# Second attention of a two-layer kernel: scores of four heads in one burst every second step, with one PSUM bank for the projections

**Profiler page.** How to read it: one execution, slowest core, us unless ns; L and a number is a source line. 1 busy time by engine, 2 the same in 40 slices (tenths; PEclk the granted TensorE clock), 3 DMA queues, 4 the chain that set the end, 5 groups by cost and what they waited for, 6 DMA issues and landing times. The chain is left out here.

```text
span 2604.6 us, 58863 instructions
## 1 busy us (share of the span) xinstructions
PE 2411.9 (93%) x19064; PEld 1888.8 (73%) x19064; DVE 1646.3 (63%) x5051; ACT 1318.1 (51%) x3330; POOL 762.2 (29%) x849
## 2 busy tenths in 40 slices
PE   5999999999999959978999999999953999999998
PEld 4777777777777749966777777777732788888887
DVE  3666666666666545535777777777755656666653
ACT  3455555554555525535777777777740323332331
POOL 0112112112112134004444444444401244324442
PEclk9999999999999969988999999999965999999999
DMA  5200100000000024420111101110010233323321
GB/s 149 69 15 16 52 15 16 20 15 16 20 15 16 9 53 122 140 70 26 31 31 31 31 24 31 30 31 30 24 62 16 65 81 81 74 73 81 81 33 17
DMA packets 115136, 118.24 MB, mean 45 GB/s; under 512 B 32660, under 2 KB 104188, under 8 KB 114940
## 3 DMA queue, kind: packets, MB, share of 16 engines
q1 hardware_dynamic: 76128, 93.81, 11.8%
q0 software_dynamic: 38912, 23.18, 4.9%
HBM read 90.51 MB, written 26.21 MB: 45 GB/s over the span
## 5 line engine op out<-in xcount | busy, mean ns | idle before, releaser
L2104 ACT ACTIVATE a_prob<-a_prob,a_low 100x361 f32<-100x361 f32 x512 | 301.2, 590 | 10.4 <-DVE a_low L2370 10.4
L2370 DVE CUSTOM_DVE_ANT_0 a_prob<-a_scores,a_mask 100x361 f32<-100x361 f32 x512 | 251.6, 528 | 54.5 <-PE a_scores L2256 31.7
L2272 PEld LDWEIGHTS a_pt<-ident,a_prob 100*121 100x121 f32 x1536 | 184.5, 186 | 138.5 <-issue 94.8
L2120 ACT ACTIVATE a_PT<-a_pt 121x600 f32<-121x600 f32 x256 | 172.1, 672 | 142.8 <-PE a_pt L2272 139.0
L1372 POOL DMA_INDIRECT out_x<-e_y,e_token_of x64 | 135.5, 2118 | 359.1 <-ACT e_y L1536 342.8
L2272 PE MATMUL a_pt<-ident,a_prob 100*121 100x100 f32 x1536 | 228.3, 285 | 1.6 <-ACT a_PT L2120 1.5
L2256 PE MATMUL a_scores<-a_KT,a_QT 32*100 32x361 f32 x1024 | 222.1, 508 | 5.4 <-POOL a_KT L1997 4.6
L423 ACT ACTIVATE a_prob<-a_prob,a_low 100x461 f32<-100x461 f32 x256 | 173.7, 678 | 95.0 <-DVE a_low L755 95.0
L1522 ACT ACTIVATE e_sg<-e_gate 128x500 f32<-128x500 f32 x128 | 75.4, 589 | 286.6 <-PE e_up L1453 269.6
L755 DVE CUSTOM_DVE_ANT_0 a_prob<-a_scores,a_mask 100x461 f32<-100x461 f32 x256 | 153.3, 637 | 103.7 <-PE a_scores L606 96.0
L1715 DVE TENSOR_TENSOR e_sg<-e_sg,e_up 128x500 f32<-128x500 f32 x128 | 86.4, 675 | 188.4 <-ACT e_sg L1522 187.9
(11 more groups left out here) (310 smaller groups left out, 6781.0 us busy)
## 6 DMA issues: line engine op xcount, KB each, us to landing
a_ctx_in<-in_ctx SPq DMA_DIRECT2D x64, 256.0 KB, 2.8
raw_up<-in_W SPq DMA_DIRECT2D x8, 1024.0 KB, 10.4
raw_down<-in_W SPq DMA_DIRECT2D x8, 1024.0 KB, 5.4
raw_up<-in_pre SPq DMA_DIRECT2D x8, 1024.0 KB, 5.0
raw_gate<-in_gate SPq DMA_DIRECT2D x8, 1024.0 KB, 7.9
raw_down<-in_post SPq DMA_DIRECT2D x8, 1024.0 KB, 12.6
a_ctx_in<-in_ctx SPq DMA_DIRECT2D x64, 105.0 KB, 2.5
disp<-zero SPq DMA_DIRECT2D x2, 2000.0 KB
```

The costliest lines, as they stand in the source:

```text
L2104: nc.scalar.activation(prob[:, k % 8, 0:SC], prob[:, k % 8, 0:SC], ACT.Exp, bias=low[:, k % 8:k % 8 + 1], scale=-1.0, accum_out=rsum[:, tu ...
L2120: nc.scalar.activation(PT[:, PT_SLOT[s], :, :], pt_ps[:KC1, :, 0:NC1 * S], ACT.Copy).then_inc(PT_ready, 1)
L2272: last = nc.tensor.transpose(pt_ps[:KC1, r, c * S:(c + 1) * S], prob[:, k % 8, c * KC1:(c + 1) * KC1], ident[:S, :S])
L2370: v.tensor_tensor_reduce(out=prob[:, k % 8, 0:SC], in0=scores_ps[SCORE_BANK[k]][:S, 0:SC], in1=mask[:, turn_of, :], scale=1.0, scalar=FLT_ ...
```

**Timings so far.**

| what | value |
|---|---|
| time, median of 3 | 2608.62 us (2606.13 to 2617.36) |
| the profiled execution: its own time, its span | 2606.43 us, 2604.6 us |
| TensorE matmul (PE) busy | 2411.9 us, 93% |
| TensorE weight load (PEld) busy | 1888.8 us, 73% |
| VectorE (DVE) busy | 1646.3 us, 63% |
| ScalarE (ACT) busy | 1318.1 us, 51% |
| GpSimd (POOL) busy | 762.2 us, 29% |
| exponential, 512 of them | 301.2 us, 590 ns each |
| minimum, 512 of them | 251.6 us, 528 ns each |
| copy of P^T, 256 of them | 172.1 us, 672 ns each |
| score instructions, 1024 of them | 222.1 us, 508 ns each |

**Computes.**

```python
x = x + _L1_xattn_ref(_layernorm(x), ctx, ctx, wq, bq, wk, bk, wv, bv, wo, bo, mask)

def _L1_xattn_ref(query, key, value, ...):          # H = 16, D = 16
    q = _rope((query @ wq.T + bq).reshape(b, ql, H, D))
    k = _rope((key @ wk.T + bk).reshape(b, sl, H, D))
    v = (value @ wv.T + bv).reshape(b, sl, H, D)
    mask = causal + key_padding                      # -1e9 where hidden
    scores = einsum('bqhd,bkhd->bhqk', q, k) / sqrt(D) + mask
    attn = softmax(scores)
    out = einsum('bhqk,bkhd->bqhd', attn, v).reshape(b, ql, E)
    return out @ wo.T + bo
```

**Modification.** The scores of four heads (two steps) are issued together, as the last work of every even step, into four banks instead of three. VectorE takes the minima of all four in the odd step that follows. The projections keep one bank ("front") in place of two, with the first two value tiles in its two halves; x and q move to the free end of the second P^T bank, so that their products come ahead of the transposes of steps 0 and 2 and are copied out behind the copy of P^T. In odd steps ScalarE copies P^T first and then takes both exponentials; in even steps the copy stays between the two. The values move from steps 5 and 6 to steps 4 and 7, and some of VectorE's small work to even steps.

```diff
@@ -1770,7 +1770,7 @@
...
         PT_SLOT = (3, 0, 1, 2, 4, 0, 1, 2)
-        SCORE_BANK = tuple(k % 3 for k in range(15)) + (1,)
+        BANKS = 4
         def place(k):
@@ -1778,12 +1778,6 @@
         def head_of(k):
...
             return 8 * m + 2 * j + o
-
-        def bank_before(k):
-            q = k - 1
-            while SCORE_BANK[q % H1] != SCORE_BANK[k]:
-                q -= 1
-            return q
         def three_terms(high, low, right_high, right_low):
@@ -1833,17 +1827,17 @@
...
-        scores_ps = [pb(f"scores{i}", [P, 512]) for i in range(3)]
+        scores_ps = [pb(f"scores{i}", [P, 512]) for i in range(BANKS)]
         pt_ps = pb("pt", [P, 2, 512])
-        front = [pb(f"front{i}", [P, 512]) for i in range(2)]
+        front = pb("front", [P, 512])
         tail_ps = pb("tail", [P, 512])
...
         logits_ps = tail_ps[:S, 480:480 + E]
-        xT_ps = front[0][:, 0:DC * S].rearrange("p (j s) -> p j s", j=DC)
-        q_ps = front[0][:, 0:DC * S]
+        q_ps = pt_ps[:, 1, NC1 * S:(NC1 + DC) * S]
+        xT_ps = q_ps.rearrange("p (j s) -> p j s", j=DC)
@@ -2056,7 +2050,7 @@
...
                     act.wait_ge(cT_done, DC * b + c + 1)
-                    nc.scalar.activation(ctxT_h[:, c, 0:SC], front[1][:, 0:SC], ACT.Copy).then_inc(c_high, 1)
+                    nc.scalar.activation(ctxT_h[:, c, 0:SC], front[:, 0:SC], ACT.Copy).then_inc(c_high, 1)
                 def q_evacuate(b):
@@ -2069,17 +2063,19 @@
...
                     act.wait_ge(k_done, DC * b + m + 1)
-                    nc.scalar.activation(Kb[:, m, :], front[1 - m][:, 0:SC], ACT.Identity, bias=bk[:, m:m + 1], scale=1.0).then_inc(Kb_ready, 1)
+                    nc.scalar.activation(Kb[:, m, :], front[:, 0:SC], ACT.Identity, bias=bk[:, m:m + 1], scale=1.0).then_inc(Kb_ready, 1)
                 def front_step(b, s):
-                    if s == 1:
-                        xT_evacuate(b)
-                        cT_evacuate(b, 0)
-                    if s == 2:
-                        cT_evacuate(b, 1)
-                        q_evacuate(b)
+                    if s in (1, 2):
+                        cT_evacuate(b, s - 1)
                     if s in (3, 4):
                         k_evacuate(b, s - 3)
+
+                def beside_pT(b, s):
+                    if s == 0:
+                        xT_evacuate(b)
+                    if s == 2:
+                        q_evacuate(b)
                 def rT_evacuate(b):
@@ -2125,8 +2121,13 @@
...
                             front_step(b + 1, s)
-                        exp_of_step(b, turn_of, s + 1, 0)
+                        if s % 2 == 0:
+                            exp_of_step(b, turn_of, s + 1, 0)
                         pT_evacuate(b, s)
+                        if is_within(b + 1):
+                            beside_pT(b + 1, s)
+                        if s % 2 == 1:
+                            exp_of_step(b, turn_of, s + 1, 0)
                         exp_of_step(b, turn_of, s + 1, 1)
@@ -2134,6 +2135,7 @@
...
                     front_step(0, s)
+                    beside_pT(0, s)
                 exp(0, 0, 0)
@@ -2147,7 +2149,7 @@
                 def x_transposes(b):
...
-                    wait(pe, V_ready, NC1 * (b - 1) + 2)
+                    wait(pe, Qb_ready, DC * b)
                     for c in range(DC):
@@ -2159,7 +2161,7 @@
...
                     for t, (k0, n) in enumerate(CTX_TILES):
-                        last = nc.tensor.transpose(front[1][:, k0:k0 + n], ctx_in[:n, t, c * P:(c + 1) * P], ident[:n, :n])
+                        last = nc.tensor.transpose(front[:, k0:k0 + n], ctx_in[:n, t, c * P:(c + 1) * P], ident[:n, :n])
                     last.then_inc(cT_done, 1)
                 def queries(b):
@@ -2172,42 +2174,47 @@
                 def keys(b, m):
...
                     if m == 1:
-                        pe.wait_ge(Qb_ready, DC * (b + 1))
+                        pe.wait_ge(Kb_ready, DC * b + 1)
                     ms = slice(m * P, (m + 1) * P)
...
                     for n, (w, x) in enumerate(terms):
-                        last = mm(front[1 - m][:, 0:SC1], w, x, start=(n == 0), stop=(n == len(terms) - 1))
+                        last = mm(front[:, 0:SC1], w, x, start=(n == 0), stop=(n == len(terms) - 1))
                     last.then_inc(k_done, 1)
                 def values(b, j):
-                    if j < 2:
-                        pe.wait_ge(Kb_ready, DC * b + j + 1)
-                    else:
-                        pe.wait_ge(V_ready, NC1 * b + 1)
+                    if j == 0:
+                        pe.wait_ge(Kb_ready, DC * b + DC)
+                    if j == 2:
+                        pe.wait_ge(V_ready, NC1 * b + 2)
                     js = slice(j * KC1, (j + 1) * KC1)
...
                     for n, (x, w) in enumerate(terms):
-                        last = mm(front[(j + 1) % 2][:KC1, 0:D], x, w, start=(n == 0), stop=(n == len(terms) - 1))
+                        last = mm(front[:KC1, (j % 2) * D:(j % 2 + 1) * D], x, w, start=(n == 0), stop=(n == len(terms) - 1))
                     last.then_inc(v_done, 1)
                 def front_step(b, s):
+                    if s in (0, 1):
+                        c_transposes(b, s)
+                    if s in (2, 3):
+                        keys(b, s - 2)
+                    if s == 4:
+                        values(b, 0)
+                        values(b, 1)
+                    if s == 7:
+                        values(b, 2)
+
+                def beside_transposes(b, s):
+
                     if s == 0:
-                        c_transposes(b, 0)
                         x_transposes(b)
                     if s == 1:
+                        pe.wait_ge(xT_ready, b + 1)
+                    if s == 2:
                         queries(b)
-                        c_transposes(b, 1)
-                    if s == 2:
-                        keys(b, 0)
                     if s == 3:
-                        keys(b, 1)
-                    if s == 5:
-                        values(b, 0)
-                        values(b, 1)
-                    if s == 6:
-                        values(b, 2)
+                        pe.wait_ge(Qb_ready, DC * (b + 1))
                 def r_transposes(b):
@@ -2252,8 +2259,8 @@
...
                         rows = slice(32 * j, 32 * j + 32)
-                        wait(pe, masked, H1 * b + bank_before(k) + 1)
-                        mm(scores_ps[SCORE_BANK[k]][:S, 0:SC], QT[rows, turn_of, o, m, :], KT[rows, turn_of, m, :],
+                        wait(pe, masked, H1 * b + k - BANKS + 1)
+                        mm(scores_ps[k % BANKS][:S, 0:SC], QT[rows, turn_of, o, m, :], KT[rows, turn_of, m, :],
                            start=True, stop=True).then_inc(scores_done, 1)
                 def score_of_step(b, turn_of, s):
@@ -2265,6 +2272,8 @@
                 def transposes(b, s):
                     wait(pe, PT_ready, STEPS * b + s)
+                    if is_within(b + 1):
+                        beside_transposes(b + 1, s)
                     for r in range(2):
@@ -2290,7 +2299,6 @@
                 def body(b, turn_of):
                     for s in range(STEPS):
-                        score_of_step(b, turn_of, s + 2)
                         transposes(b, s)
@@ -2298,11 +2306,15 @@
...
                             weigh(b, turn_of, 0)
+                        if s % 2 == 0:
+                            score_of_step(b, turn_of, s + 2)
+                            score_of_step(b, turn_of, s + 3)
...
                 for s in range(STEPS):
+                    beside_transposes(0, s)
                     front_step(0, s)
@@ -2337,7 +2349,7 @@
                 def c_low(b, c):
                     dve.wait_ge(c_high, DC * b + c + 1)
-                    v.tensor_tensor(ctxT_l[:, c, 0:SC], front[1][:, 0:SC], ctxT_h[:, c, 0:SC].bitcast(F32), ALU.subtract).then_inc(c_split, 1)
+                    v.tensor_tensor(ctxT_l[:, c, 0:SC], front[:, 0:SC], ctxT_h[:, c, 0:SC].bitcast(F32), ALU.subtract).then_inc(c_split, 1)
                 def make_mask(b, turn_of):
@@ -2358,16 +2370,16 @@
                 def v_evacuate(b, turn_of, j):
                     halves = V[:, turn_of, :].rearrange("p (o x) -> p o x", o=2)[:, :, j * D:(j + 1) * D]
-                    dve.wait_ge(v_done, NC1 * b + j + 1)
+                    dve.wait_ge(v_done, NC1 * b + max(j + 1, 2))
                     v.tensor_tensor(halves.rearrange("p o (g e) -> p o g e", e=2 * HD1)[:, :, :, 0:HD1],
-                                    front[(j + 1) % 2][:KC1, 0:D].rearrange("p (g o e) -> p o g e", o=2, e=HD1),
+                                    front[:KC1, (j % 2) * D:(j % 2 + 1) * D].rearrange("p (g o e) -> p o g e", o=2, e=HD1),
                                     bv[:KC1, :].rearrange("p (g o e) -> p o g e", o=2, e=HD1), ALU.add).then_inc(V_ready, 1)
                 def minimum(b, turn_of, k):
...
```

(39 more changed lines are left out.)

**Predicted.** TensorE's own work was taken to set the pace in the second attention (22.73 us a batch); 3.6 us of waits against 2.6 saved gave +1.0 us x 32 = 32 us, hence 2638 us, range 2575 to 2675.

**After the run.** Slower: a run takes 5.2% more time than it did.

The changed kernel takes 2743.16 us (median of 4, 2741.89 to 2745.71) against 2609.85 us before: ratio 1.0517, 95% interval 1.05 to 1.0535. It is slower by 133 us, as forecast in direction and four times as much as forecast in size.

What follows compares the result with a forecast made beforehand.

Steps and rivals of the forecast that it cites:

- The burst saves what it should: Second attention: four heads' scores together hold TensorE some 0.9 us instead of 2 x 0.78, saving 2.6 us a batch.
- The chain through ScalarE: After four heads' scores: transposes, copy of P^T, two exponentials; about 3.6 us, 4.2 us with the last transposes.
- The sum at full clock: Per batch of the second attention: 3.6 us of waits against 2.6 us saved, +1.0 us, times 32 = 32 us.
- waits of 1.9, 0.9 and 0.6 us: TensorE idle in steps 5, 3 and 7, which have little other TensorE work to cover the chain through ScalarE.
- a wait costs its own length: Second attention: TensorE's waits entered the sum as idle time only, 3.6 us a batch, with no term for the clock.

**Why the direction was right and the size wrong.**

**What was measured, and its cause.** The forecast was 2638 us, slower by 32; the change makes the kernel 133 us slower (2743.16 against 2609.85 us). The main cause is TensorE's clock. The new order leaves TensorE waiting 1.33 us for an exponential in step 5 and 0.30 us for a row of VectorE in step 6; behind these waits the granted clock falls to 0.50 (1.2 GHz) and stays there for some 10 of the 27.30 us of a batch. With twelve unused matmuls in the first wait, and nothing else changed, the clock is 1.00 over the 500 us of this stage that were measured and the kernel takes 2619.58 us: 124 of the 133 us come back, though the chain that makes the wait is exactly as long as it was (3.01 us from the burst to the next transposes).

**The burst saves what it should, and more.** I had estimated 0.9 us for the scores of four heads against 2 x 0.78 for two pairs. The trace has 0.80 us, so a batch saves 4 x (1.56 - 0.80) = 3.0 us of TensorE instead of 2.6. That heads in different row groups run side by side is also what the Trainium skill says ("TensorE: Matmul & The Clock Gate", Part 3: Packing small matmuls), and the trace agrees: four heads take 0.80 us, two take 0.78.

**The chain through ScalarE was forecast rightly.** Burst, transposes, copy of P^T, exponential, exponential: I put 3.6 us from the burst to the second half of the next transposes. The trace has 1528.36 for the burst and 1531.37 for the first half of the transposes; the second exponential starts at 1531.22 and takes 0.58, so the second half cannot start ahead of 1531.80, 3.4 us behind the burst.

**The sum at full clock was nearly right, in part by luck.** At full clock, with the wait filled, a batch takes 23.23 us against 22.73 before, so the new order costs 0.5 us a batch: 3.0 us saved and so, by difference, some 3.5 us lost, where I had 2.6 and 3.6 and hence 1.0. The single terms did not come out. I had put waits of 1.9, 0.9 and 0.6 us into steps 5, 3 and 7; the rows show 1.33 us in step 5 and, with that wait filled, 0.30 us in step 3 and none in step 7, besides 0.29 us in step 6 that I did not have. In the changed kernel TensorE is open for 39 of 500 us, 2.1 us a batch and not 3.6. Much of the rest stands in the rows as longer work: transposes of 1.14 us in place of 0.88, whose second half needs the second exponential. Over the launch the filled kernel is 0.33% slower than the kernel before. So even without the fall of the clock the change would not have been a gain; but the forecast sum stands for 9 of the 133 us only.

**The step that failed: that a wait costs its own length.** The forecast added up idle microseconds at a clock taken as given, 1.00 as in the rows of before. The fall of the clock was no term of it: it was put at nothing, without a reason. It is worth 27.30 - 23.23 = 4.1 us a batch, eight times the 0.5 us of the sum that had been argued. (One batch of 4.6 us more, times 32, would be 146 us; the launch as a whole shows 133, and not every batch has the fall: an early one keeps the clock at 1.00 and takes 23.06 us.) The Trainium skill describes such a case ("TensorE: Matmul & The Clock Gate", Part 1, HAM oscillation): TensorE waits once in every turn of a loop and each turn starts slow again. The trace agrees in kind, with one fall in every batch of the 500 us; but the waits of the page's case are of several us, for a DMA, and here waits of 1.33 and 0.30 us for other engines were enough.

**What else could have been the cause, and is not.** The bursts as such are not: the filled kernel has them at full clock, and with the scores back in pairs, all else as changed, the clock was lower still (0.70 over 500 us, 2954.05 us). The single projection bank and the places of x and q are not: they are the same in the filled kernel. Too little TensorE work in a batch is not: the same twelve matmuls in step 4, outside the wait, gave 2734.21 us and a clock of 0.89, so 9 us back and not 124. And with the pairs, filling their two waits brought 2954.05 down to 2678.37 us, clock 1.00.

**What stays open.** How much waiting it takes. In the order of the kernel before, one wait of 0.98 us a batch left the clock at 1.00 (2650.40 us); in the order with pairs, waits of 0.55 and 0.98 us in neighbouring steps lowered it; in the changed kernel 1.33 and 0.30 us did. One wait can be enough: in an early batch of the changed kernel a wait of 1.49 us in step 5, with none in step 6, has the clock at 0.50 right behind it. But the length does not decide alone: the batch before that has the same wait of 1.49 us and keeps the clock at 1.00, and with the twelve matmuls in step 4 one batch of five keeps it behind waits of 1.33 and 0.30 us. What else decides was not measured, nor why the clock stays down for 10 us in the changed kernel, for 20 in the one with pairs, and for some 4 to 10 with the work in step 4.

**To carry to other kernels.**

When TensorE is busy throughout, price a new wait twice: by its length, and by what the clock does behind it. Look for the granted clock in stretches of a microsecond around the wait, since the mean of a stage (0.82 here) does not say that it is half for 10 us in each batch; and look at several turns of the loop, since it can fall in some and not in others. Unused matmuls in the wait are a cheap test: they separate the price of the clock (124 us here) from that of the order (9 us), and if the time comes back, the next step is to put useful work there.

**What the runs showed of the hardware that had not been expected.**

- Waits of 1.33 and 0.30 us in neighbouring steps took the clock to 0.50, and it came back only after some 10 us in which TensorE was busy all the time. 1.44 us more work a batch, ahead of the waits, made the kernel 9 us faster (2734.21 against 2743.16 us), since the clock was low for a shorter time: with the same waits in every batch it fell in four of five batches only.
- Four heads' score products in four row groups take 0.80 us, two heads' in two of them 0.78 us.
- With more TensorE work and less open time (475 of 500 us busy against 461) the kernel with two heads' scores in every step was slower by 211 us than the changed one: the busy share does not tell the clock (0.70 against 0.82).
